# Placing the gate's small products between the wide products of the next pair of sequences

## The diff under test

The 24 records of the gate's first layer (12 small float32 products of 2 columns, two records each) stood in one run after `down4` of step 2. Now one small product is issued behind each of the 6 wide products of `up` in step 2 and in step 3. The gate's later parts move: `gate_hidden` and `gate_spread` from step 2 to 4, `gate2` from 4 to 5, `gate_max` from 4 to 5, `gate_exp` and `gate_norm` from 5 to 6, the three parts of `mix_nets` from steps 5, 6, 7 to 6, 7, 8, and `z_high` and `z_low` from step 8 to step 9, ahead of `net_out` of network 0. After the last pair the order of the work is as before.

```diff
-        def up(p, st):
+        def up(p, st, beside=()):
...
                 for m, (w, x, k) in enumerate(seq):
                     last = mm(out[:, :], w[:, k, fs], x[:, k, :], start=m == 0, stop=m == len(seq) - 1)
+                    if m == len(seq) - 1:
+                        last.then_inc(q.hp, 1)
+                    for step in beside[m:m + 1]:
+                        step()
+                return
...
-        def gate1(p):
+        def gate1(p, m, i):
+
+            n, k = i // KD, i % KD
+            last = mm(bank[GT][:, 2 * m:2 * m + 2], g1_sb[:, n * KD + k, m * P:(m + 1) * P], nets[:, (2, 0, 1)[n], k, 0:PR:S],
+                      start=i == 0, stop=i == 3 * KD - 1)
+            if m == KD - 1 and i == 3 * KD - 1:
+                last.then_inc(q.g1_ps, 1)
+
+        def gate_wait(p):
             pe.wait_ge(q.ne_d, 3 * p + 3)
             pe.wait_ge(q.ne_a, 3 * p + 3)
-            for m in range(KD):
-                for n, net in enumerate((2, 0, 1)):
-                    for k in range(KD):
-                        last = mm(bank[GT][:, 2 * m:2 * m + 2], g1_sb[:, n * KD + k, m * P:(m + 1) * P], nets[:, net, k, 0:PR:S],
-                                  start=n == 0 and k == 0, stop=n == 2 and k == KD - 1)
-            last.then_inc(q.g1_ps, 1)
...
         def mix(p, prev, pre):
             for st in range(3 * KF):
-                up(p, st)
+                if prev and st == 2:
+                    gate_wait(p - 1)
+                if prev and st in (2, 3):
+                    up(p, st, [partial(gate1, p - 1, st - 2, i) for i in range(3 * KD)])
+                else:
+                    up(p, st)
                 if st >= 2:
                     down4(p, st - 2)
                 if prev:
-                    if st == 2:
-                        gate1(p - 1)
-                    if st == 4:
+                    if st == 5:
                         gate2(p - 1)
...
 # ScalarE, in mix
                 fn(ring[st % 3][0][:, :], bank[HB[st % 3]][:, :], ACT.Relu).then_inc(q.h4h, 1)
+                if prev and st == 9:
+                    z_high(p - 1)
                 if st in (KF + 1, 2 * KF + 1):
                     net_out(p, st // KF - 1)
...
-                if prev and st == 2:
+                if prev and st == 4:
                     gate_hidden(p - 1)
-                if prev and st == 5:
+                if prev and st == 6:
                     gate_exp(p - 1)
-                if prev and st == 8:
-                    z_high(p - 1)
...
 # VectorE, in mix
+                if prev and st == 9:
+                    z_low(p - 1)
                 if st in chunk_at(p):
                     type_low(p, chunk_at(p).index(st))
...
                 if prev:
-                    if st == 2:
+                    if st == 4:
                         gate_spread(p - 1)
-                    if st == 4:
+                    if st == 5:
                         gate_max(p - 1)
-                    if st == 5:
+                    if st == 6:
                         gate_norm(p - 1)
                         mix_nets(p - 1, 0)
-                    if st in (6, 7):
-                        mix_nets(p - 1, st - 5)
-                    if st == 8:
-                        z_low(p - 1)
+                    if st in (7, 8):
+                        mix_nets(p - 1, st - 6)
```

More of the change, by code:

```diff
@@ L19 @@
 from collections import namedtuple
+from functools import partial
 import concourse.bass as bass
@@ L833, in _ @@
         mix(NP - 1, True, False)
-        gate1(NP - 1)
+        gate_wait(NP - 1)
+        for m in range(KD):
+            for i in range(3 * KD):
+                gate1(NP - 1, m, i)
         gate2(NP - 1)
```

## What the kernel has to compute

```python
B, S, D, F, E = (8, 256, 256, 1024, 5)      # S as the kernel is called
s0 = relu(x @ swi[0]) @ swo[0]
s1 = relu(x @ swi[1]) @ swo[1]
h  = relu(einsum('bsd,bdf->bsf', x, wi[type_label]))
eo = einsum('bsf,bfd->bsd', h, wo[type_label])
gate_in = concatenate([eo[:, 0], s0[:, 0], s1[:, 0]], axis=-1)   # (B, 3 D)
w = softmax(relu(gate_in @ g1) @ g2, axis=-1)                    # g1 (3 D, D), g2 (D, 3)
w = w[:, :, None, None]
z = eo * w[:, 0] + s0 * w[:, 1] + s1 * w[:, 2]
y = real(ifft(einsum('bnd,do->bno', fft(z), w_freq))) + bias
```

## The kernel as it stood

| what | value |
|---|---|
| time, median of 3 | 648.79 us |
| time of the profiled execution | 650.01 us |
| its span | 648.3 us |
| PE busy (matmul) | 554.5 us, 86% |
| PEld busy (weight load) | 464.8 us, 72% |
| DVE busy (VectorE) | 387.2 us, 60% |
| ACT busy (ScalarE) | 286.8 us, 44% |
| POOL busy (GpSimd) | 189.1 us, 29% |
| mean granted clock of TensorE | 0.92 of full speed |
| the chain that ended last | PE 67%, DVE 14%, issue 8%, ACT 5% |

### One profiled run, no edit

The page is one execution under the profiler, slowest core; times in us unless marked ns, Lnnn a source line. Parts: engine busy times, 40 slices in busy tenths (PEclk is TensorE's granted clock), DMA queues, the critical chain, the costliest instruction groups (busy, mean ns, idle before and its releaser), DMA issues.

```text
span 648.3 us, 9894 instructions
## 1 busy us (share of the span) xinstructions
PE 554.5 (86%) x3253; PEld 464.8 (72%) x3262; DVE 387.2 (60%) x653; ACT 286.8 (44%) x588; POOL 189.1 (29%) x304
## 2 busy tenths in 40 slices
PE   0699999997847667788498999999999999999993
PEld 0598898987622444455276899878988899878982
DVE  2547979775776779788435453584347552483314
ACT  2256666565216666688134324351244322352210
POOL 3253737321416458656650014000320010000000
PEclk9799999998675789899689899899999999899996
DMA  6643454436232322111252212220242120130100
GB/s 206 208 130 104 138 146 138 113 99 196 87 129 57 83 87 69 53 50 43 65 179 99 96 66 66 99 98 33 82 104 80 59 97 0 66 131 0 34 1 32
DMA packets 31356, 58.68 MB, mean 91 GB/s; under 512 B 7890, under 2 KB 19252, under 8 KB 31188
## 3 DMA queue, kind: packets, MB, share of 16 engines
q1 hardware_dynamic: 26916, 50.50, 24.2%
q0 software_dynamic: 2176, 5.52, 3.5%
q10 hardware_dynamic: 2224, 2.16, 1.0%
HBM read 52.39 MB, written 5.78 MB: 90 GB/s over the span
## 4 chain that ended last, share of the span: by engine, by line
PE 67%; DVE 14%; issue 8%; ACT 5%; POOL 3%; SPq 1%; DMA 1%; DVEq 0%; ACTq 0%; POOLq 0%
PE bank L779 21%; PE bank L751 15%; PE bank L758 7%; PE bank L594 6%; PE bank L569 4%; PE bank L700 4%; PE bank L806 2%; PE bank L789 2%; DVE hf L1359 2%; PE bank L719 2%; DVE wq L1124 1%; ACT g_sb L992 1%; PE bank L710 1%; PE bank L506 1%; POOL gat_first L1709 1%
## 5 line engine op out<-in xcount | busy, mean ns | idle before, releaser
L1465 DVE SCALAR_TENSOR_TENSOR ring_lo<-bank,ring_hi 128x512 fp32r<-128x512 f32 x96 | 66.1, 690 | 131.1 <-ACT ring_hi L1068 130.9
L1068 ACT ACTIVATE ring_hi<-bank 128x512 fp32r<-128x512 f32 x96 | 57.2, 598 | 170.2 <-PE bank L751 103.7
L751 PE MATMUL bank<-x_hi,sw 128*128 128x512 f32 x256 | 94.1, 414 | 1.4 <-DVE x_lo L1395 1.4
L779 PE MATMUL bank<-ring_hi,sw 128*128 128x512 f32 x256 | 91.4, 398 | 2.7 <-DVE nets L1404 2.3
L779 PEld LDWEIGHTS bank<-ring_hi,sw 128*128 128x128 f32 x256 | 48.9, 191 | 16.1 <-issue 5.1
L751 PEld LDWEIGHTS bank<-x_hi,sw 128*128 128x128 f32 x256 | 50.5, 197 | 13.5 <-DVE x_lo L1395 1.8
L1714 POOL TENSOR_TENSOR xs<-gat,bias_b 128x1024 f32 (+1 forms) x3 | 7.3, 2428 | 160.4 <-DVE gat L1354 160.4
L751 PE MATMUL bank<-x_lo,sw 128*128 128x512 f32 x128 | 52.6, 411 | 0.0
L779 PE MATMUL bank<-ring_lo,sw 128*128 128x512 f32 x128 | 50.8, 397 | 0.0
L1459 DVE TENSOR_TENSOR tw_lo<-raw,tw_hi 128x1024 fp32r<-128x1024 f32 x32 | 39.2, 1224 | 7.4 <-ACT tw_hi L1062 7.1
L594 PE MATMUL bank<-w_hi,h_hi 128*128 128x288 f32 x128 | 38.5, 301 | 0.0
(11 more groups left out here) (263 smaller groups left out, 1449.6 us busy)
## 6 DMA issues: line engine op xcount, KB each, us to landing
raw<-in_wi SPq DMA_DIRECT2D x16, 512.0 KB, 3.3
raw<-in_wo SPq DMA_DIRECT2D x16, 512.0 KB, 3.5
w_raw<-in_gT SPq DMA_DIRECT2D x10, 512.0 KB, 4.1
w_odd<-in_gT SPq DMA_DIRECT2D x8, 512.0 KB, 4.5
raw<-in_sw SPq DMA_DIRECT2D x8, 512.0 KB, 3.5
w_raw<-in_dT SPq DMA_DIRECT2D x5, 512.0 KB, 3.3
y_d<-ys SPq DMA_DIRECT2D x20, 128.0 KB, 1.7
x_raw<-in_xT SPq DMA_DIRECT2D x4, 512.0 KB, 6.5
```

Of the source, the lines that this page charges most:

```text
L751: last = mm(out[:, :], w[:, k, fs], x[:, k, :], start=m == 0, stop=m == len(seq) - 1)
L779: last = mm(bank[AC[m]][:, cs], w[:, f, ms], x[:, cs], start=f == 0 and t == 0 and b != 1, stop=f == KF - 1 and t == 2, skip_group_check=True)
L1068: fn(ring[st % 3][0][:, :], bank[HB[st % 3]][:, :], ACT.Relu).then_inc(q.h4h, 1)
L1465: stt(lo[:, :], bank[HB[st % 3]][:, :], 0.0, hi[:, :].bitcast(F32), ALU.max, ALU.subtract).then_inc(q.h4l, 1)
```

## A guess before measuring

TensorE's own chain of products was taken as the bound, with small products costing their own time. From 648.8 us, minus 0.5 for the filled gap, plus 6.2 for later `down4` starts, came 654.5 us, range 650.8 to 657.0.

## Measured

The edit cost 1.2% of the run time.

The changed kernel took 656.91 us, the median of four runs (654.94 to 657.3), against 648.79 before. The ratio is 1.0116, with a 95% interval of 1.0094 to 1.0137: slower, by 6 to 9 us. The profiled span is 655.5 us against 648.3.

A forecast was written before the change was run, and what follows sets the result against it.

The forecast's parts named there:

- The main cause: Step 10, three pairs: later gate parts make `down4` start 2.05 us later, losing about 6.2 us.
- no slack: Step 10 before the change: copy of network 0 at 505.50, `down4` at 506.33, a wait already without slack.
- The sizes of the links: Steps 9 to 10: last sum 503.8 to 505.2, `z_hi` 1.05 us, `z_lo` 1.22, copy 0.68, `down4` near 508.4.
- The small products cost the same between wide ones: Steps 2 and 3: two records behind each wide product should cost the same 2.6 us as in a run.
- The way in which the kernel would have become faster: Small loads hide behind wide products, 7.7 us gone in three pairs: 646.8 us; faster by over 0.5% given 0.07.
- I expect no gain from the interleaving itself: Steps 2 and 3: spreading the small products gains nothing except the filled gap, about 0.5 us over three pairs.
- a filled gap of 0.16 us: Ahead of the old `down4` of step 2: the gap is filled now, about 0.5 us over three pairs.

## Looking back

### Why the prediction was right, and the one step that failed

**The main cause, as predicted: a wait of 2.1 us in each of three pairs, 6.4 us in all.** The weighted sum of the pair before is formed in the buffer of network 0. The next copy of network 0 may overwrite it only when both parts of its split are made. The change moved the last part of the sum and the splits one step later, and that copy, for which TensorE waits in step 10, had no slack: before, TensorE's product started 0.15 us after the copy's end. The prediction said that `down4` (the product that adds the hidden features into the banks) would start 2.05 us later and cost 6.2 us; the trace shows waits of 2.1 us, 6.4 in total. The sizes of the links were right as well: from the start of the last sum to `down4` it took 4.7 us, where 4.6 had been added up. With the sum formed in the buffer of network 2 and the copy put ahead of the splits, at the same steps otherwise, the kernel took 646.65 us in place of 656.91, and the wait went to 0.7 us in all.

**The small products cost the same between wide ones, as predicted.** A small product takes 0.22 us behind a wide one and 0.215 us (2.58 us for 12) in a run. The way in which the kernel would have become faster, small loads that hide behind the wide products so that all 2.58 us of a pair vanish, did not occur. The Trainium skill, "TensorE: Matmul & The Clock Gate", section "Back-to-back issue gap", says that the spacing in a stream of loads and products is set by both operations. The trace agrees: two records take 0.22 us with their loads, though they have only 2 columns each.

**The step that failed: "I expect no gain from the interleaving itself."** The pace was right and the conclusion was not, since TensorE's clock was left out. With the interleaving alone the kernel took 644.91 us, 4.3 us faster than before, where a filled gap of 0.16 us in each of three pairs, 0.5 us, had been counted. The run of 24 small records lowered the clock: behind it, in pairs 1 and 3 of the kernel before, six wide products took 2.21 and 2.77 us, where they took 1.51 in pair 2 without a fall, and in pair 1 the granted clock was 0.57 in the four microseconds after it (the two levels are 0.5, which is 1.2 GHz, and 1.0). In the four profiled kernels in which the products stand between wide ones this place was at full clock in 12 pairs of 12; in the two with the run it fell in 4 of 6. What decides between a fall and none after the same run stays open. In pair 2 of the kernel before, where the clock did not fall, the interleaving is still worth 0.43 us (the pair took 74.53 us with the interleaving alone and 74.96 before): the gap of 0.16 us, and `down4` behind it, which took 1.63 us in place of 1.38. Pair 3 had no such gap.

**The same omission on the other side: an idle wait costs more than its length.** After the wait of 2.1 us the clock fell in two of three pairs of the changed kernel, at 1.58 and 1.53 us each. When 8 useless wide products filled the wait, the kernel took 652.53 us, 4.4 us less, with no fall in the pairs; by the traces the pairs account for 3.1 us of that. The Trainium skill, "TensorE: Matmul & The Clock Gate", section "Part 1: The HAM clock gate", says that the array's clock is halved when the engine was not busy and is released by activity. The trace agrees for the wait, after which the clock fell in 3 of 6 pairs of the two kernels that have it. For the run of small products the records show the engine busy for 4.00 of 4 us and the clock falls all the same, so a busy share in the profile does not tell it.

**The sum, and where it was lucky.** Predicted were 648.8 - 0.5 + 6.2 = 654.5 us, with a range of 650.8 to 657.0; the measured 656.91 is just inside. For the three pairs that is 5.7 us more than before, and between the two profiled executions they took 5.4 us more. Set against the kernel with the interleaving alone, the changed kernel has 6.3 us of wait and 3.1 of falls, and the kernel before has 0.9 us for the small gaps of pairs 1 and 2 and 3.1 of falls: 6.3 + 3.1 - 0.9 - 3.1 = 5.4. So two falls of the clock went, two others came, and they cost the same. The prediction knew of neither, and that they cancelled in these two executions is luck.

The profiled executions differ by 7.2 us. Of what lies outside the pairs, 0.6 us is ahead of pair 1, where nothing was changed, and 1.2 us after the last pair. There the run of 24 small records, which the change leaves as it was, took 3.96 us in place of 2.85, with the clock falling inside it (0.79 from 632 to 636 us). It also took 3.71 us with the later parts alone changed and 4.19 us with the wait filled, and 2.85 us in the kernel before, with the interleaving alone and with the sum in another buffer; what decides it stays open.

### What to carry to other kernels

Before a part is moved to a later step, follow the buffer that it reads or writes to the next instruction that overwrites it: an idle engine's work can sit in a write-after-read chain that ends on the busiest engine, and the slack is that of the last link. Test the halves of a mixed change apart: here one half gained 4 us and the other lost 10. Count clock with every wait or run of tiny products on TensorE: both were followed by a few microseconds at half clock in half to two thirds of the cases here.

### What the runs showed of the hardware that was not expected

- A run of 24 records of float32 products with 2 columns (2.58 us, busy all the time by the records) was followed by a fall of TensorE's granted clock in 4 of 6 pairs, and each fall cost about 1.6 us. The same records between wide products were followed by none in 12 pairs.
- After a wait of 2.1 us between dense stretches it fell in 3 of 6 pairs, at 1.5 to 1.6 us each; after waits of 0.2 to 0.3 us (with the sum in another buffer, and with the wait filled) in none of 6.
- Adding 24 wide products (1.86 us in each of three pairs by their pace) made the kernel 4.4 us faster, 3.1 of them in the three pairs.
